# An 8-head attention pass over edges: half of VectorE's weighing moves to GpSimd

**Trace summary.** The page is one execution under the profiler, slowest core; times in us unless marked ns, Lnnn a source line. Parts: engine busy times, 40 slices in busy tenths (PEclk is TensorE's granted clock), DMA queues, the critical chain, the costliest instruction groups (busy, mean ns, idle before and its releaser), DMA issues.

```text
span 6766.4 us, 103433 instructions
## 1 busy us (share of the span) xinstructions
PE 4690.0 (69%) x20674; PEld 3236.2 (48%) x20675; DVE 4362.1 (64%) x11395; ACT 2504.8 (37%) x7600; POOL 4666.6 (69%) x5272
## 2 busy tenths in 40 slices
PE   2555555879999999857676666577767765555555
PEld 1333343556666666644444444344444443443433
DVE  5555555569999999756666667466656665444446
ACT  0000000239999999645555555422222140000004
POOL 5777777356666666477777775777777647777771
PEclk7877777889999999977777777777777787777775
DMA  3333334468888888554444443444444543333334
GB/s 83 104 104 104 104 105 102 88 203 252 252 252 252 252 251 251 134 171 131 130 128 128 132 131 66 138 132 131 132 137 130 101 144 105 104 104 105 104 104 104
DMA packets 499185, 962.08 MB, mean 142 GB/s; under 512 B 105402, under 2 KB 296605, under 8 KB 491711
## 3 DMA queue, kind: packets, MB, share of 16 engines
q0 software_dynamic: 240064, 696.46, 37.7%
q1 hardware_dynamic: 258845, 263.03, 12.2%
HBM read 895.84 MB, written 64.63 MB: 142 GB/s over the span
## 4 chain that ended last, share of the span: by engine, by line
PE 34%; POOL 24%; issue 17%; DVE 14%; DVEq 4%; DMA 2%; ACT 2%; SPq 1%; POOLq 1%; ACTq 0%
POOL ring L712 23%; PE bank L1027 18%; DVE acc L1521 4%; PE bank L1086 3%; PE bank L1311 3%; DVE ring L1741 2%; PE bank L1053 2%; DVE sc L1581 1%; DMA ring<-g_t,stage 1%; DVEq L1763 1%; PE bank L1103 1%; PE bank L1101 1%; PE bank L1102 1%; DVE acc L1518 1%; DVE ohc L1746 1%
## 5 line engine op out<-in xcount | busy, mean ns | idle before, releaser
L1027 PE MATMUL bank<-ring,ohc 128*128 128x256 f32 (+3 forms) x8800 | 3061.0, 494 | 1365.9 <-DVE acc L1539 338.2
L1027 PEld LDWEIGHTS bank<-ring,ohc 128*128 128x128 f32 x8800 | 1982.8, 244 | 2147.7 <-DVE acc L1539 921.3
L712 POOL DMA_INDIRECT ring<-g_t,stage x1760 | 1736.1, 986 | 525.0 <-issue 470.7
L712 POOL DMA_INDIRECT ring<-kv_t,stage x880 | 880.2, 1000 | 438.4 <-issue 262.6
L1521 DVE TENSOR_TENSOR acc<-acc,bank 128x261 f32 (+1 forms) x1760 | 745.8, 424 | 577.4 <-PE bank L1027 480.4
L712 POOL DMA_INDIRECT ring<-in_x,stage x880 | 836.9, 951 | 265.9 <-issue 257.0
L712 POOL DMA_INDIRECT ring<-xs_t,stage x880 | 835.8, 950 | 260.8 <-issue 259.3
L1539 DVE TENSOR_TENSOR acc<-acc,bank 128x256 f32 x1760 | 736.2, 418 | 220.5 <-DVE acc L1539 203.8
L827 ACT ACTIVATE ring<-ring 128x32 f32<-128x32 f32 x3520 | 751.0, 306 | 0.0
L796 ACT ACTIVATE ohc<-iota,rel_c 128x128 f32<-128x128 f32 x1760 | 557.3, 388 | 73.9 <-PE bank L1027 73.2
L1531 DVE TENSOR_SCALAR ohc<-iota,rel_c 128x128 f32<-128x128 f32 x880 | 203.9, 313 | 480.8 <-PE bank L1027 468.8
(11 more groups left out here) (312 smaller groups left out, 5753.6 us busy)
## 6 DMA issues: line engine op xcount, KB each, us to landing
aux<-relb_t SPq DMA_DIRECT2D x56, 1024.0 KB
aux<-q_t SPq DMA_DIRECT2D x880, 64.0 KB
relx<-relb_t SPq DMA_DIRECT2D x55, 512.0 KB
ring<-g_t,stage POOLq DMA_INDIRECT x1760, 2.8
x<-ring SPq DMA_DIRECT2D x21, 896.0 KB, 4.2
ring<-x SPq DMA_DIRECT2D x21, 896.0 KB, 9.4
mk<-mk SPq DMA_DIRECT2D x445, 32.1 KB
ring<-in_x,stage POOLq DMA_INDIRECT x880, 2.8
```

Of the source, the lines that this page charges most:

```text
L712: g_.indirect_dma_start(out=rings[L][:, slot, 0:W], out_offset=None, in_=table[L][:, :], in_offset=bass.IndirectOffsetOnAxis(ap=stage[:, s ...
L1027: return mm(banks[k % AB][:, 0:width], ohc[:, hot, :], rg[:, slot, vo:vo + width], start=True, stop=True)
```

**Starting point.**

- median of 3 runs: 6769.13 us (6750.99 to 6773.38)
- the profiled execution: 6768.2 us, span of the core 6766.4 us
- busy in the span: TensorE 4690.0 us (69%), VectorE 4362.1 us (64%), ScalarE 2504.8 us (37%), GpSimd 4666.6 us (69%)
- busy in 1550 to 2770 us, inside the 8-head pass (1220 us): TensorE 1146.30, VectorE 1141.11, ScalarE 1152.15, GpSimd 822.62 us
- granted TensorE clock in that stretch: 1.00 of full speed

**Reference program.**

```python
x = _layernorm(x + _L0_gnn_ref(x, ..., edge_weight, src, dst), axis=-1)
x = _layernorm(x + _L1_gnn_ref(x, ...), axis=-1)      # 8 heads of 32 values
x = _layernorm(x + _L2_gnn_ref(x, ...), axis=-1)
x = _layernorm(x + _L3_gnn_ref(x, ...), axis=-1)

def _L1_gnn_ref(feats, edge_index, ...):
    ...
    qe = q[:, c, :]
    ke = k[:, r, :]
    ve = v[:, r, :]
    sim = jnp.einsum('hed,hed->eh', qe, ke) * scale
    m = jax.ops.segment_max(sim, c, num_segments=bs)
    p = jnp.exp(sim - m[c])
    s = jax.ops.segment_sum(p, c, num_segments=bs)
    attn = p / s[c]
    out_e = attn.T[..., None] * ve
    ...
    agg = jax.ops.segment_sum(out_e, c, num_segments=bs)
    return agg @ Wo.T + bo
```

**Patch.** In the 8-head pass VectorE weighs only tiles 0 to 3 of a batch. GpSimd weighs tiles 4 to 7: after it has issued the 16 gathers of batch b it waits for the weights of batch b - 1 and multiplies its four tiles in one instruction, then goes on to the gathers of batch b + 1. It reports on a semaphore of its own, `wp`, for which TensorE waits before tile 4. The pass of GpSimd is no longer a loop over four batches at a time but 55 batches written out one after the other; the other passes keep the loop. `weighed` is the count from which later passes reckon `wv`, which is now raised once per batch in this pass.

```diff
 def weighed(L):
-    return (0, 0, 2 * NB, 2 * NB + TS[2] // 4)[L]
+    return (0, 0, NB, NB + TS[2] // 4)[L]
...
-                four_batches(pool, L, gathers)
+
+                def weigh_four(c):
+
+                    pool.wait_ge(p["w"], c + 3)
+                    pool.nop(nofuse=True)
+                    four = rings[1][:, c % 2 * G + 4:c % 2 * G + 8, :]
+                    vv = four[:, :, 256:512].rearrange("p s (h d) -> p s h d", h=H1)
+                    wv = four[:, :, 512:512 + H1].unsqueeze(3).to_broadcast([128, 4, H1, 32])
+                    g_.tensor_tensor(vv, vv, wv, ALU.mult).then_inc(p["wp"], 1)
+                if L == 1:
+                    for b in range(NB):
+                        gathers(b // 4, b % 4)
+                        if b > 0:
+                            weigh_four(b - 1)
+                    weigh_four(NB - 1)
+                else:
+                    four_batches(pool, L, gathers)
                 barrier(pool)
...
-                                if L == 1 and k < 8:
-                                    pe.wait_ge(p["wv"], b * 2 + (k // 4 + 1))
+                                if L == 1 and k == 0:
+                                    pe.wait_ge(p["wv"], b + 1)
+                                if L == 1 and k == 4:
+                                    pe.wait_ge(p["wp"], b + 1)
                                 if L == 1 and k >= 8:
                                     pe.wait_ge(p["wa"], b * 2 + (k // 4 - 1))
...
                             weigh_four(0)
                             if scores:
                                 load_offsets(b, par, 0)
-                            weigh_four(1)
                             pair(1)
                             add(0, 1)
                             dots(1)
```

More of the change, by code:

```diff
@@ L358, in gnn_kernel @@
                 p.update({k: sem(f"{k}{L}") for k in (
-                    "wv", "wa", "oc", "oht", "rx", "s", "st", "ch1", "row", "ch2", "col", "ch3", "px", "pb", "w",
+                    "wv", "wa", "wp", "oc", "oht", "rx", "s", "st", "ch1", "row", "ch2", "col", "ch3", "px", "pb", "w",
                     "mk0", "mk1")})
```

**Estimate beforehand.** Once its 0.34 us wait per batch for VectorE is gone, ScalarE itself was to set the period: 55 x 0.34 = 18 us less, 1 to 2 us given back in the last batch, so 6769 - 17 = 6752 us, within 6735 to 6785.

**Effect.** New time over old: 0.9975, so close to no change.

The kernel after takes 6745.27 us (median of 20 runs, 6737.73 to 6752.23) against 6765.88 us of the kernel before on the same chips (20 runs, 6750.99 to 6773.38): a ratio of 0.9975, 95% interval 0.9969 to 0.9981. By the ratio 17 us have gone, by its interval 13 to 21 us; the two medians lie 20.6 us apart.

The account below looks back on a forecast made before the run.

Parts of the forecast that it names:

- 55 times 0.34 us: 8-head pass: ScalarE's 0.34 us wait for VectorE goes in each of 55 batches, 18 us less in all.
- GpSimd's weighing fits into the time in which it waited for TensorE: 8-head pass: GpSimd waits 175.0 us for TensorE's sums in 55 batches, 3.2 us each, so weighing tiles 4 to 7 fits.
- The product takes up to 3.1 us, by four times a 128x256 one: GpSimd's weighing of tiles 4 to 7: bounded at four times its 0.768 us 128x256 f32 product or sum, 3.1 us.
- Little room is left: GpSimd in the 8-head pass: weighing of up to 3.1 us against 3.2 us of waiting per batch fits, with little left.
- The forecast's other side: 8-head pass: a 4 us product or memory contention makes GpSimd the bound, 0.8 us more per batch, about 6813 us; slower 0.22.
- A gather that took 1.84 us while VectorE weighed may get back to 0.95 and give some room: GpSimd's gathers in the 8-head pass: one slowed to 1.84 us beside VectorE's weighing may return to 0.95 us.
- The written-out program is worth nothing: GpSimd's 8-head pass: the written-out program has gathers of the same kind, so nothing was added for it.
- The cap is ScalarE's wait for VectorE, 16.5 us in 49 batches, 0.34 us each: 8-head pass: the batch shortens only by ScalarE's wait for VectorE's last softmax difference, 0.34 us; then ScalarE sets the period.
- The last batch gives back 1 to 2 us: End of the 8-head pass: nothing hides the slower engine in the last batch, which costs 1 to 2 us.

**Why the prediction was right.**

The forecast was 6752 us, 17 us under the kernel before, as the sum of 55 times 0.34 us less 1 to 2 us at the end of the pass. Measured were 6745.27 us, and 17 us by the ratio of 0.9975 (0.9969 to 0.9981). That both say 17 us is in part luck. 55 times 0.34 is 18.7, which the forecast took as 18; the period fell by 0.39 us, which makes 21 us in 55 batches; and by the interval the gain is anything from 13 to 21 us.

The main cause: the change takes 1.2 us per batch out of VectorE's order, but the batch gets only 0.39 us shorter (23.99 to 23.60 us), because ScalarE's own order fills the new period. After the change ScalarE stands still for the 0.60 us of TensorE's turn back, which was there before, and in one batch of seven for 0.26 us more; before it waited 0.33 us in every batch for VectorE. Two runs show that it is ScalarE. With one of its eight tiles left out (1.7 us less) the kernel before kept its period, 23.99 us, while the period of the kernel after fell to 23.06 us.

Point by point:

- *GpSimd's weighing fits into the time in which it waited for TensorE.* Right. Its gathers' wait for TensorE's sums fell by 107.8 us, and its product took 105.8 us. With tiles 4 to 7 weighed by nobody the kernel took 0.9976 of the time before, the same as with GpSimd weighing them.
- *The product takes up to 3.1 us, by four times a 128x256 one.* That bound was loose: 1.92 us. A part of the time does not grow with the size: products of 512, 1024 and 1280 elements took 1.05, 1.92 and 2.36 us, which makes 1.7 us per 1000 elements and a fixed part of some 0.2 us (an estimate; the operands differ). By that a product of 256 would take 0.6 us; why it took 0.768 is not shown.
- *Little room is left.* Right: 1.05 us more of GpSimd work per batch lengthened the batch by 0.20 us, 1.91 us more by 1.16 us, which put the kernel 0.6% above the one before. The forecast's other side, a product of 4 us that makes GpSimd the bound and the time 6813 us, was real: with 1.91 us more, close to that case, the ratio was 1.0063, some 6809 us. By an estimate from these runs, 1.2 us more (the 0.85 us that were free and the 0.39 us gained) would have used up the whole gain.
- *A gather that took 1.84 us while VectorE weighed may get back to 0.95 and give some room.* Hardly: all 880 gathers of the pass took 880.2 us before and 875.4 after. Of 787 gathers 49 took over 1.15 us before, 1.78 on the mean, all beside the weighing; after, it is 67 of 801, 33 beside the weighing with 1.52 us on the mean and 34 beside another instruction of VectorE, a compare, with 1.33.
- *The written-out program is worth nothing.* Right: alone it gave 0.9997 (0.9988 to 1.0006), and the change with the loop kept gave 0.9967 (0.9955 to 0.9979).
- *The cap is ScalarE's wait for VectorE, 16.5 us in 49 batches, 0.34 us each.* Right in kind, and a little small: the period fell by 0.39 us. The wait shows 0.33 us of idle time, but taking it away brings its two neighbours 0.43 us closer (0.61 to 0.19 us from start to start), since ScalarE then starts the second before the recorded end of the first; waits that are left in one batch of seven take back 0.05. As a measure of the gain the row of the waiting engine was good to 0.05 us a batch, where VectorE's own saving would have promised 1.2.
- *The last batch gives back 1 to 2 us.* Right in size, wrong in reason. There VectorE begins to weigh 2.84 us after ScalarE's `corr` starts, against 1.14 before, 1.7 us later; with tiles 4 to 7 weighed by nobody it was 1.14 again. It isn't that the batch waits for GpSimd's product; that product holds up one of VectorE's, as the last section shows.

What no run settled: why VectorE's last softmax difference is late in one batch of seven, which then takes 23.85 us where the others take 23.48 or 23.61. It isn't GpSimd's weighing: with tiles 4 to 7 weighed by nobody there are as many such waits, seven of together 1.8 us between 1550 and 2700 us.

**What to carry to other kernels.**

Before work is moved off an engine, look for the next engine's wait on it: that row, not the time that is moved, tells the size of the gain. Here it said 0.34 us and 0.39 us came, where 1.2 us were taken away. Then look for which order is full behind it; giving one of ScalarE's tiles to GpSimd as well, once VectorE was relieved, doubled the gain to 0.5%, while in the kernel before even leaving that tile out was worth nothing. GpSimd, which issues the gathers, could take elementwise work here in the time it waited for ring slots. Its instruction fell where VectorE had an operand in PSUM, the memory of TensorE's sums, or one operand in all; what it costs in a steady batch beside VectorE's products from SBUF, the memory of the ring, no run shows.

**What the runs showed of the hardware.**

GpSimd's product can hold up a product of VectorE with both operands in SBUF. In the last batch, with no gathers left to wait behind, both start on the same semaphore. From the timeline of the kernel after:

```profile
2794.62 1.91 POOL L725 TENSOR_TENSOR ring<-ring 128x1024 f32<-128x1024 f32 x1 [28.63 <-ACT corr L879]
2794.69 2.12 DVE L1779 TENSOR_TENSOR acc<-acc,corr 128x256 f32 x1 [2.15 <-ACT corr L879]
...
2796.97 1.23 DVE L1759 TENSOR_TENSOR ring<-ring 128x1024 f32<-128x1024 f32 x1
```

VectorE's 128x256 product, whose median is 425 ns, took 2.12 us: it ended 0.28 us after GpSimd's. With GpSimd's product 2.36 us long (five tiles) it took 2.56 us, and with tiles 4 to 7 weighed by nobody 0.42. In the steady batches GpSimd's product falls on VectorE's instructions with one operand in PSUM (L1608, L1536) or with one operand in all (L1599), and there the 145 of them that started under it took 1.22, 0.48 and 1.21 us, as always. The Trainium skill, SBUF — State Buffer, section "Who interferes with whom", says the same: a VectorE instruction with two SBUF inputs contends with a GpSimd instruction that reads SBUF, and the later one blocks. The trace agrees, with 2.12 us in place of 0.42.

The gathers feel VectorE too. Between 1560 and 2740 us of the kernel before, 49 of 787 gathers took over 1.15 us, 1.78 on the mean, and all 49 overlap VectorE's weighing, whose operands are both in SBUF; 146 that started during products from PSUM took 0.946 us on the mean. Two operands in SBUF are not enough for it: 45 gathers that lay over 0.1 us beside a scan of 128x128 and 40 beside the product of 128x256, both with all their operands there, and beside neither the weighing nor the compare, took 0.945. What in the weighing holds a gather up is open. After the change VectorE's bf16 compare of 2048 elements does it as well, since gathers now start beside it. From the timeline after:

```profile
2224.96 0.75 DVE L1589 TENSOR_SCALAR oht<-relx,iota_p 128x2048 bf16<-128x2048 bf16 x1
2225.04 1.48 POOL L712 DMA_INDIRECT ring<-kv_t,stage  x1 [0.30 <-issue]
```

Of the gathers that overlap it, 34 took over 1.15 us, 1.33 on the mean. And in the run with the weighing done twice, a drain of GpSimd behind its gathers and a product stood for 1.9 us per batch (104.4 us in 55), as long as the 128x1024 product itself; whether it waited for the product or for the gathers is not shown.
